# Feature products in four row groups of 32, and expert output products that keep the weights in place

## The diff under test

In the feature stage the contraction is cut into four row groups of 32; each matmul has 128 moving columns, and each row group has a PSUM bank of its own for both tiles of a round. The signal to ScalarE comes once a round, behind the last product; VectorE's key sums wait for all four relu passes of the round. In the expert stages the output weights become the stationary operand and the 448 hidden columns move, so the sums are transposed: at the end of the stage ScalarE and VectorE copy them from PSUM, TensorE transposes them into two other banks, and VectorE adds them to the rows. The hidden buffers become 448 wide.

```diff
 def features(b, u):
     if u == 0:
         pe.wait_ge(k_lo_ready, Z + 6 * (b + 1))
         pe.wait_ge(scored, 1)
+    else:
+        pe.wait_ge(feat_act, Z + 2 * KT * b + 4 * u - 2)
     for x in range(2):
         t = 2 * u + x
-        if u > 0:
-            pe.wait_ge(feat_act, Z + 2 * KT * b + 4 * u + 2 * x - 4)
         for g in range(2):
+            at = slice((2 * x + g) * P, (2 * x + g + 1) * P)
             for y, (k, wt) in enumerate(split(k_parts, wf_parts)):
-                for h in range(2):
-                    r = slice(h * SP, (h + 1) * SP)
-                    ins = pe.matmul(ps[0:KP, bank_of(u, 2 * x + h), g * FH:(g + 1) * FH],
-                                    k[r, g, t * KP:(t + 1) * KP], wt[r, h * FH:(h + 1) * FH],
+                for r in range(RG):
+                    rows = slice(r * QUAD, (r + 1) * QUAD)
+                    ins = pe.matmul(ps[0:KP, bank_of(u, r), at],
+                                    k[rows, g, t * KP:(t + 1) * KP], wt[rows, r * P:(r + 1) * P],
                                     start=(y == 0), stop=(y == 2))
-        ins.then_inc(feat_mm, 1)
+    ins.then_inc(feat_mm, 2)
...
 # ScalarE, one round
-for x in range(2):
-    act.wait_ge(feat_mm, Z + KT * b + 2 * u + x + 1)
-    for h in range(2):
-        act.activation(feat[:, u % 2, x, h, :], ps[0:KP, bank_of(u, 2 * x + h), :], ACT.Relu) \
-            .then_inc(feat_act, 1)
+act.wait_ge(feat_mm, Z + KT * b + 2 * u + 2)
+for r in range(RG):
+    act.activation(feat[:, u % 2, r, :], ps[0:KP, bank_of(u, r), :], ACT.Relu) \
+        .then_inc(feat_act, 1)
...
 # VectorE, key sums of one round
 for x in range(2):
-    dve.wait_ge(feat_act, Z + 2 * KT * b + 4 * u + 2 * x + 2)
+    dve.wait_ge(feat_act, Z + 2 * KT * b + 4 * u + 4)
...
-        dve.scalar_tensor_tensor(feat_sum[:, :, :], feat[:, u % 2, x, :, :],
+        dve.scalar_tensor_tensor(feat_sum[:, :, :], feat[:, u % 2, :, x * 2 * P:(x + 1) * 2 * P],
...
 def down(n, s, first=False, last=False):
     pe.wait_ge(hid_lo_ready, n + 1)
-    for t in range(PAIRS):
+    for c in range(DC):
+        at = slice(4 * P + c * P, 4 * P + (c + 1) * P)
         for m, (h, wt) in enumerate(split((hid_hi, hid_lo), (w_hi, w_lo))):
-            ins = pe.matmul(ps[:, t // 2, (t % 2) * D:(t % 2 + 1) * D],
-                            h[:, s % 2, t * P:(t + 1) * P], wt[:, s, 4 * P:4 * P + D],
-                            start=(first and t % 2 == 0 and m == 0), stop=False,
-                            skip_group_check=True)
-        if last and t == 1:
+            ins = pe.matmul(ps[:, c, 0:TOK], wt[:, s, at], h[:, s % 2, :],
+                            start=(first and m == 0), stop=(last and m == 2))
+        if last and c == 0:
             ins.then_inc(half_mm, 1)
     ins.then_inc(down_mm, 1)
+
+def turn_out():
+    for c in range(DC):
+        pe.wait_ge(cols_sb, c + 1)
+        for t in range(PAIRS):
+            ins = pe.transpose(ps[:, 2 + t // 2, t % 2 * D + c * P:t % 2 * D + (c + 1) * P],
+                               out_cols[:, c, t * P:(t + 1) * P], core.ident[:, :])
+            if c == DC - 1 and t % 2:
+                ins.then_inc(out_turned, 1)
...
+act.copy(unpad(out_cols[:, 0, :]), packed(ps[:, 0, 0:TOK])).then_inc(cols_sb, 1)
...
+dve.tensor_copy(unpad(out_cols[:, 1, :]), packed(ps[:, 1, 0:TOK])).then_inc(cols_sb, 1)
-for a, done, count in ((0, half_mm, 1), (1, down_mm, tiles)):
-    dve.wait_ge(done, count)
+for a in range(2):
+    dve.wait_ge(out_turned, a + 1)
     rows = core.x_rows[:, 2 * a:2 * a + 2, :].rearrange("p i d -> p (i d)")
-    link(dve.tensor_tensor(rows, rows, ps[:, a, :], ALU.add))
+    link(dve.tensor_tensor(rows, rows, ps[:, 2 + a, :], ALU.add))
```

More of the change, by code:

```diff
@@ L920 @@
 QUAD = 32
+RG = P // QUAD
 ROUNDS = KT // 2
@@ L925 @@
 FG = 512
-FH = FG // 2
 F32R = mybir.dt.float32r
@@ L961, in memory_attention_and_features @@
         w_all = core.w_all
-        feat_sum = w_all[0:KP, 0:2, :]
+        feat_sum = w_all[0:KP, 0:2, :].rearrange("p a (b n) -> p (a b) n", b=2)
         wk_parts, wv_parts, wf_parts = core.wk_parts, core.wv_parts, core.wf_parts
@@ L977, in memory_attention_and_features @@
         k_hi, k_lo = k_parts = parts("k", [P, 2, LK])
-        feat = sb("feat", [KP, 2, 2, 2, FG])
+        feat = sb("feat", [KP, 2, RG, 4 * P])
         v_now = sb("v_now", [KP, 2, 2, HP, VW])
@@ L1136, in quad_of @@
                 return ps[r:r + VW, 7, at + p // 4 * P:at + (p // 4 + 1) * P]
-            def columns_of(p):
-                return p // 4 * FH + p % 2 * P
             def add_sums(b, u):
@@ L1149, in add_sums @@
                     for p in range(HP):
-                        at = columns_of(p)
+                        at = (2 * x + p // 4) * P
                         ins = pe.matmul(quad_of(p, 0), v_now[:, u % 2, x, p, :],
-                                        feat[:, u % 2, x, p % 4 // 2, at:at + P],
+                                        feat[:, u % 2, p % 4, at:at + P],
                                         start=(u == 0 and x == 0 and p < 4), stop=False, skip_group_check=True)
@@ L1159, in key_sums @@
                 for p in range(HP):
-                    at = columns_of(p)
+                    at = p // 4 * P
                     r = (p % 4) * QUAD
                     ins = pe.matmul(ps[r:r + 1, 7, 2 * P + p // 4 * P:2 * P + (p // 4 + 1) * P], ones[:, :],
-                                    feat_sum[:, p % 4 // 2, at:at + P],
+                                    feat_sum[:, p % 4, at:at + P],
                                     start=False, stop=False, skip_group_check=True)
@@ L1361, in sequence @@
                             dve.wait_ge(w_lo_ready, len(weights))
-                            dve.tensor_scalar(feat_sum[:, :, :], feat[:, 0, 0, :, :], mask_now[:, 0:1], None,
+                            dve.tensor_scalar(feat_sum[:, :, :], feat[:, 0, :, 0:2 * P], mask_now[:, 0:1], None,
                                               ALU.mult).then_inc(key_summed, 1)
@@ L2414, in moe @@
         prod = sb("prod", [P, 2, TOK])
-        hid = sb("hid", [P, 2, T])
+        hid = sb("hid", [P, 2, TOK])
+        out_cols = sb("out_cols", [P, DC, T])
         x_hi = sb("x_hi", [P, DC, T], F32R)
@@ L2419, in moe @@
         w_lo = sb("w_lo", [P, SLOTS, 4 * P + D], F32R)
-        hid_hi = sb("hid_hi", [P, 2, T], F32R)
-        hid_lo = sb("hid_lo", [P, 2, T], F32R)
+        hid_hi = sb("hid_hi", [P, 2, TOK], F32R)
+        hid_lo = sb("hid_lo", [P, 2, TOK], F32R)
         comb = sb("comb", [P, T], F32R)
@@ L2436, in moe @@
          w_hi_ready, w_lo_ready, up_mm, silued, product, scaled, hid_hi_ready, hid_lo_ready, owner_mm,
-         down_mm, half_mm, cleared) = (sem(tag + n) for n in (
+         down_mm, half_mm, cleared, cols_sb, out_turned) = (sem(tag + n) for n in (
             "gate_mm", "maxed", "exped", "combined", "comb_turned", "comb_hi_ready", "comb_lo_ready",
             "x_hi_ready", "x_lo_ready", "w_hi_ready", "w_lo_ready", "up_mm", "silued", "product", "scaled",
-            "hid_hi_ready", "hid_lo_ready", "owner_mm", "down_mm", "half_mm", "cleared"))
+            "hid_hi_ready", "hid_lo_ready", "owner_mm", "down_mm", "half_mm", "cleared", "cols_sb", "out_turned"))
         def tok(x, c):
@@ L2541, in _ @@
             down(tiles - 1, SLOTS - 1, last=True)
+            turn_out()
             if shared_gate:
@@ L2599, in _ @@
                 hidden(n, n % SLOTS)
+            act.wait_ge(half_mm, 1)
+            act.wait_ge(cleared, 2)
+            act.copy(unpad(out_cols[:, 0, :]), packed(ps[:, 0, 0:TOK])).then_inc(cols_sb, 1)
         @block.vector
@@ L2604, in _ @@
             dve.memset(comb[:, :].bitcast(F32), 0.0).then_inc(cleared, 1)
-            link(dve.memset(hid[:, :, :], 0.0))
+            dve.memset(out_cols[:, :, :], 0.0).then_inc(cleared, 1)
             def split_weights(n, s):
@@ L2666, in gated @@
                 dve.wait_ge(owner_mm, n + 1 if per_owner == 1 else i + 1)
-                dve.tensor_tensor(unpad(hid[:, s % 2, :]), packed(prod[:, s % 2, :]), packed(ps[:, 6, 0:TOK]),
+                dve.tensor_tensor(hid[:, s % 2, :], prod[:, s % 2, :], ps[:, 6, 0:TOK],
                                   ALU.mult).then_inc(scaled, 1)
@@ L2680, in _ @@
                 gated(n, n // SLOTS, n % SLOTS, more=(n + 2 < tiles))
-            for a, done, count in ((0, half_mm, 1), (1, down_mm, tiles)):
-                dve.wait_ge(done, count)
+            dve.wait_ge(down_mm, tiles)
+            dve.wait_ge(cols_sb, 1)
+            dve.wait_ge(cleared, 2)
+            dve.tensor_copy(unpad(out_cols[:, 1, :]), packed(ps[:, 1, 0:TOK])).then_inc(cols_sb, 1)
+            for a in range(2):
+                dve.wait_ge(out_turned, a + 1)
                 rows = core.x_rows[:, 2 * a:2 * a + 2, :].rearrange("p i d -> p (i d)")
-                link(dve.tensor_tensor(rows, rows, ps[:, a, :], ALU.add))
+                link(dve.tensor_tensor(rows, rows, ps[:, 2 + a, :], ALU.add))
                 if more_stages:
```

(2 more changed lines are left out.)

## What the kernel has to compute

```python
# layer 2, linear attention: features of the keys and their sums
k = heads(key, Wk, bk, Sk)                       # 16 heads of 16
k_prime = relu(einsum('bhnd,fd->bhnf', k, Wkf))  # 64 features of each head
k_prime = k_prime * attention_mask[:, None, :, None]
kv = einsum('bhnf,bhne->bhfe', k_prime, v)
k_sum = sum(k_prime, axis=2)

# layers 1 and 3, mixture of experts: (16 experts of 176, shared 704), (8 experts of 512, shared 512)
h = silu(x @ w_gate.T) * (x @ w_up.T)
acc = acc + h @ w_down.T * combine[:, None]
```

## Where the time went without the edit

| | |
|---|---|
| time, median of 3 runs | 1579.59 us (1578.41 to 1580.48) |
| profiled execution, its own time | 1587.02 us |
| its span in the trace | 1585.7 us |
| mean granted TensorE clock | 0.979 of full speed |
| TensorE busy | 1491.9 us (94%) |
| VectorE busy | 1042.1 us (66%) |
| ScalarE busy | 722.3 us (46%) |
| chain that ended last | TensorE 76%, VectorE 14%, ScalarE 4% |

### Its profile

One profiled execution on the slowest core, in us unless ns is written; L12 is line 12 of the kernel. 1 busy time (PEld: TensorE's weight loads), 2 busy tenths in 40 slices (PEclk: granted clock), 3 DMA queues, 4 the chain that ended last, 5 costly groups with the idle time before them and its releaser, 6 DMA issues.

```text
span 1585.7 us, 29010 instructions
## 1 busy us (share of the span) xinstructions
PE 1491.9 (94%) x11306; PEld 1271.3 (80%) x11306; DVE 1042.1 (66%) x1525; ACT 722.3 (46%) x1275; POOL 216.2 (14%) x218
## 2 busy tenths in 40 slices
PE   6997999999999799988899999999999999989998
PEld 3565677877878699766789899999999999888997
DVE  6685677789898766457775555555555554586665
ACT  2463354544454444331444444444444544454553
POOL 3430030005787000000000000000000000000000
PEclk9999999999999899999999999999999999998999
DMA  6213242121200233100411111111111120123331
GB/s 182 67 52 124 73 146 113 45 118 45 118 1 2 97 114 107 38 1 30 151 43 40 40 40 40 40 46 56 55 40 40 41 66 1 38 90 100 117 118 47
DMA packets 27784, 108.08 MB, mean 68 GB/s; under 512 B 5671, under 2 KB 7847, under 8 KB 23143
## 3 DMA queue, kind: packets, MB, share of 16 engines
q1 hardware_dynamic: 24068, 95.40, 17.8%
q0 software_dynamic: 2624, 7.77, 1.7%
q10 hardware_dynamic: 978, 3.31, 0.6%
HBM read 106.00 MB, written 0.46 MB: 67 GB/s over the span
## 4 chain that ended last, share of the span: by engine, by line
PE 76%; DVE 14%; ACT 4%; issue 3%; DMA 2%; POOL 0%; ACTq 0%; SPq 0%; DVEq 0%; POOLq 0%
PE psum L2039 14%; PE psum L2016 13%; PE psum L2496 10%; PE psum L2511 6%; PE psum L2055 4%; PE psum L1128 4%; PE psum L1110 3%; PE psum L1095 2%; DVE c_w_all L1366 2%; PE psum L1151 2%; PE psum L2104 1%; PE psum L2095 1%; PE psum L1079 1%; PE psum L2026 1%; DVE c_k_lo L1337 1%
## 5 line engine op out<-in xcount | busy, mean ns | idle before, releaser
L2039 PE MATMUL psum<-a_r_hi,a_p_store 125*128 125x256 f32 x1344 | 259.2, 278 | 1.4 <-issue 0.8
L2193 ACT CAST a_p_store<-psum 125x512 fp32r<-125x512 f32 x168 | 98.5, 586 | 284.9 <-PE psum L2055 284.9
L2039 PEld LDWEIGHTS psum<-a_r_hi,a_p_store 125*128 125x128 f32 x1344 | 215.5, 188 | 7.9 <-issue 1.0
L2327 DVE TENSOR_TENSOR a_p_store<-psum,a_p_store 125x512 fp32r<-125x512 f32 x168 | 116.2, 691 | 159.2 <-ACT a_p_store L2193 159.2
L2039 PE MATMUL psum<-a_r_lo,a_p_store 125*128 125x256 f32 x672 | 186.1, 277 | 0.0
L1229 ACT ACTIVATE c_feat<-psum 125x512 f32<-125x512 f32 x192 | 99.1, 604 | 97.6 <-PE psum L1128 95.4
L2039 PEld LDWEIGHTS psum<-a_r_lo,a_p_store 125*128 125x128 f32 x672 | 126.6, 188 | 6.3
L1366 DVE SCALAR_TENSOR_TENSOR c_w_all<-c_feat,c_mask_now,c_w_all 125x1024 f32<-125x1024 f32 x88 | 117.7, 1338 | 20.5 <-ACT c_feat L1229 17.4
L2016 PE MATMUL psum<-a_t_hi,a_q_hi 128*128 128x500 f32 x336 | 129.8, 441 | 0.1
L2305 DVE TENSOR_REDUCE a_neg_max<-psum 128x1 f32<-128x1500 f32 x56 | 96.3, 1720 | 23.3 <-DVE a_inv L2319 19.9
L2016 PE MATMUL psum<-a_t_lo,a_q_hi 128*128 128x500 f32 x336 | 103.5, 389 | 0.0
(11 more groups left out here) (351 smaller groups left out, 3630.4 us busy)
## 6 DMA issues: line engine op xcount, KB each, us to landing
m_w<-in_m_pack SPq DMA_DIRECT2D x64, 448.0 KB, 3.3
c_ctx_t<-in_ctx_t SPq DMA_DIRECT2D x8, 1500.0 KB, 6.6
c_ctx_r<-in_ctx_r SPq DMA_DIRECT2D x8, 1500.0 KB
a_raw<-in_ctx_t SPq DMA_DIRECT2D x8, 1500.0 KB
a_raw<-in_ctx_r SPq DMA_DIRECT2D x7, 1500.0 KB
a_w<-in_a_w SPq DMA_DIRECT2D x32, 256.0 KB, 2.7
w_o<-in_w_o SPq DMA_DIRECT2D x1, 2048.0 KB, 16.8
f_w<-in_f_w SPq DMA_DIRECT2D x2, 1024.0 KB, 5.8
```

What stands on the lines that cost most here:

```text
L2039: ins = pe.matmul(ps[:, 7, 0:D], p[:, t, :], v[:, t, :], start=(t == 0 and m == 0), stop=(t == KT - 1 and m == 2))
L2193: act.copy(p_hi[:, 4 * u:4 * u + 4, :].rearrange("p t n -> p (t n)"), ps[0:KP, 6, :]).then_inc(p_hi_ready, 1)
L2327: dve.tensor_tensor(p_lo[:, p4, :].rearrange("p t n -> p (t n)"), ps[0:KP, 6, :], p_hi[:, p4, :].rearrange("p t n -> p (t n)").bitcast(F32 ...
```

## Forecast, written ahead of the run

TensorE was taken to pace both changed places, by different margins. From 1579.6 us, 8 gained in the expert stages and 12 lost in the feature stage gave about 1584 us, between 1569 and 1600 us; slower 0.47, faster 0.33.

## Timing with the edit

The edit cost 1.8% of the run time.

The changed kernel takes 1609.37 us (median of 4, 1605.31 to 1613.37) against 1580.03 us for the kernel before on the same chips: the ratio is 1.0179, 95% interval 1.0158 to 1.0200, so about 28 us slower. Forecast were 1584 us and at most 1600.

What follows compares the result with a forecast made beforehand.

Steps and rivals of the forecast that it cites:

- The price of the small products: Feature stage: 48 products at about 26 ns each plus changeover take 1.48 us a round, saving only 0.13 us.
- the changeover: Feature stage, TensorE: some 0.2 us a round set aside on top of the cost of each small product.
- The loop: Feature stage: features, ScalarE, VectorE and values of the round after next take 8.8 us per two rounds, 4.4 instead of 4.22 each.
- the feature term: Feature stage: loss with filling, tail and FP8 sequences put at 1.5 us for each of eight sequences, 12 us.
- The expert gain: Expert stages: 0.19 us less for each of 64 tiles, 12 us, less about 2 us at each stage's end; net 8 us.
- the way to the other side: Feature stage: four row groups overlap fully, features about 0.8 us, loop 4.1 us a round, no feature cost; 1571 us in all.

## Looking back

### Why the prediction was wrong

The change was forecast to cost about 4 us: 12 lost in the feature stage, 8 gained in the expert stages. It cost 28 (ratio 1.0179, interval 1.0158 to 1.0200). The main cause is the coarser signals in the feature stage, one a round to ScalarE and key sums that wait for all four relu passes: the two row groups of the kernel before with only these signals took 1614.99 us, ratio 1.0228, as slow as the feature edits alone (1.0216). The smaller products of the four row groups add nothing to it that these times can tell apart.

**The price of the small products was right.** Forecast were about 1.48 us a round for 48 products of 32 rows and 128 columns; the trace has 1.49 us, where 24 products of 64 rows and 256 columns took 1.61. (By the forecast's own figures, 1.01 us less 0.2 for 32 small products, 48 of them come to 1.22 us and with the changeover to 1.42; that it said 1.48 is 0.06 us of luck.) Four products of the new form start every 0.110 us, two of the old every 0.118. The Trainium skill, "TensorEngine Tiling (Array Packing)", section "Performance Considerations", gives each matmul an overhead of about 60 cycles, by an estimate from that figure 25 ns at 2.4 GHz. The mean of 27 ns for each product here is of that size, but the trace does not show it as a gap between single products: the four of a group mostly start within 7 ns of one another, and the next four about 0.1 us later. What sets the 0.110 us stays open. Twelve such groups leave 0.17 us for the changeover, where 0.2 was set aside.

**The loop was right.** The forecast was 8.8 us for two rounds through features, four relu passes, two key sums, masked values and values; the trace has 8.72 us. With the masked values put ahead of the key sums, TensorE ran its quiet rounds back to back again, 1.46 + 1.01 + 1.62 us.

**The step that failed is the size of the feature term: 1.5 us for each of eight sequences.** Measured with the feature edits alone: 363.2 - 333.1 = 30 us, nearly 4 a sequence. From the first relu pass of a sequence to that of the next it is 1.8 and 2.4 us more in two quiet sequences, and 4.1 to 6.2 in the four in which VectorE also prepares the FP8 weights. The estimate charged these no more than the others. About 14 of the 30 us lie between the first and the last relu pass of the sequences: 0.8 us in each of the two quiet ones, 2.3 to 2.6 in each with FP8 work. The other 16 lie behind the last relu pass, in the tail and on the way to the next sequence.

The FP8 work lies on VectorE inside the loop. A round before took 4.69 us there, from the timeline of the kernel before (start of the values in two rounds that follow each other):

```profile
469.68 0.38 PE L1110 MATMUL psum<-c_wv_hi,c_t_hi 128*125 128x256 f32 x1 [0.43 <-DVE c_v_now L1348]
...
474.37 0.38 PE L1110 MATMUL psum<-c_wv_hi,c_t_hi 128*125 128x256 f32 x1 [0.38 <-DVE c_v_now L1348]
```

After, the chain of waits has 487.04 - 476.40 = 10.64 us for two, 5.3 a round:

```profile
476.40 1.68 PE psum L1110 x12
478.08 1.49 PE psum L1129 x47
...
479.68 2.08 ACT c_feat L1225 x4
...
481.78 1.62 DVE c_w_all L1362
483.40 0.65 DVE q_wd_rows L1587
...
484.64 1.74 DVE c_w_all L1362
486.38 0.61 DVE c_v_now L1344
...
487.04 1.74 PE psum L1110 x12
488.78 2.71 PE psum L1129 x41
```

There VectorE had been the limit already, and it had been fed early by half a round's features: in the chain of waits of the kernel before, 12 feature products and two relu passes release it.

```profile
472.44 1.27 DVE c_w_all L1366
473.71 0.61 DVE c_v_now L1348
...
474.37 1.70 PE psum L1110 x12
476.06 0.92 PE psum L1128 x12
...
477.09 1.09 ACT c_feat L1229 x2
...
478.21 1.30 DVE c_w_all L1366
```

Now it waits for a full round of relu passes first. The tail grew as well: the last relu passes and two key sums stand bare at the end of a sequence, 306.38 to 311.31 us in the kernel with the masked values put ahead of the key sums. That kernel still lost 14 of the 33 us. Its feature stage is 13 us longer than before, though its rounds taken together are shorter, with FP8 work too (20.9 to 21.1 us a sequence, where they took 21.6 to 22.6): the time is lost behind the last relu pass of the sequences, 18.6 us more there, and 5.6 us less ahead of it. What share of that the clock has was not measured apart.

The chain of the changed kernel shows a further cost in its last line: features that take 2.71 us instead of 1.49, at the lower clock (granted 0.50 from 488.8 to 491.5 us, 1.2 of 2.4 GHz), just after TensorE had waited in the loop. Over the feature stage the granted clock is 0.96 in the changed kernel and 0.99 before. It follows the waits and adds to them; with the coarser signals alone it was 0.97, and the loss was as large.

**The expert gain was there, and did not last.** Forecast: 0.19 us less for each of 64 tiles, about 2 us back at the end of each stage, 8 us net. The trace has 1.22 us for six products where 1.24 were forecast, and the two stages became 5.5 and 7.7 us shorter with the expert edits alone, 13 us; the gate and up products, which the forecast left as they were, took 2.40 us a tile instead of 2.47. Yet those edits alone left the whole at 1.0002 (0.9979 to 1.0025), since the unchanged attention of layer 3 grew from 671.8 to 683.0 us. The forecast took stages whose code does not change as constant. TensorE's instruction stream had become shorter by 40 matmuls ahead of that attention (a loop's body counted once), and behind its loop TensorE then paused 3.2 us with nothing to wait for. With 40 small filler matmuls added, so that the count is as before, this pause was gone and the time fell to 0.9954 (0.9940 to 0.9968). With 40 filler matmuls taken from the kernel before, the pause appeared there. So 40 matmuls more or fewer ahead of it decide on that pause. Not every shift does: the feature edits put 1152 matmuls more ahead of the attention, and with them alone it took 671.7 us, without the pause. Of the 11 us that the attention grew, 1.7 lie ahead of its first low-part subtraction; their cause stays open. A second pause, 5.3 us on ScalarE, comes with the expert edits whether TensorE's place is restored or not, and never without them; that ScalarE's own place makes it is likely, and was not tried.

The Trainium skill, "Runtime: NRT & Kernel Launch", section "Instruction fetch mechanics", says that instructions are streamed in 16 KiB blocks fetched ahead in sequence, and that a taken branch out of the blocks at hand stalls the engine for a fetch. In the trace the pauses stand in the straight code just behind the loop, and inside TensorE's first pause the instruction queue moves a packet of 16 KiB (at 1221.5 us, in the pause from 1220.9 to 1224.1 us with the expert edits alone). That a late fetch makes it fits, but such packets also pass without a pause (at 1225.4 us in the kernel before), and no run here changed the fetching alone.

As for the way to the other side, a full overlap of four row groups with features of 0.8 us: it did not come about. The four products of a group start nearly together, but a group still takes 0.110 us, so features took 1.49 us.

### What to carry to other kernels

Before merging signals of a pipeline, write down the loop that runs through all engines and back, once for each kind of round, with the side work that shares those engines: a coarser signal puts the whole first engine's stretch ahead of the second, and this costs most where the second was already the limit. Cutting a product into more row groups pays only if the next group of products can start sooner: here four small ones held TensorE for 0.110 us, two of twice the rows and columns for 0.118. When a change shortens the instruction stream of an engine, look at the stages behind it too: compare their times in both traces, and look for "issue" waits behind loops, before crediting or blaming the edit.

### What the runs showed of the hardware

- Four fp32r products of 32 x 128 columns in four row groups start every 0.110 us, two of 64 x 256 in two row groups every 0.118 us. Weights kept in place with 448 moving columns cost 1.22 us for six products, with 256 columns 1.43 us for twelve.
- The same attention took 671.8 us without a pause behind its loop, 677.8 with TensorE's, 676.2 with ScalarE's and 683.0 with both. Behind the loop each is worth about 3 to 4.5 us, with the work that piles up; a further 1.7 to 2.3 us lie ahead of the attention's first low-part subtraction in the last three, and 1.9 in a kernel without the pauses, whose attention took 675.1 us. The changed kernel and the expert edits alone, 1152 matmuls apart ahead of it, show the same pauses at the same places.
- 48 feature products took 1.49 us at a granted clock of 1.00 and 2.71 us at 0.50.
- Taking 40 filler matmuls from layer 2's quantised network lowered its granted clock from 0.92 to 0.72 and lengthened it by 8.4 us.
